# Splitting each load by lanes over SyncE's queue and GpSimd's software queue, 120 lanes instead of 128

**Profiler page.** The page is one execution under the profiler, slowest core; times in us unless marked ns, Lnnn a source line. Parts: engine busy times, 40 slices in busy tenths (PEclk is TensorE's granted clock), DMA queues, the critical chain, the costliest instruction groups (busy, mean ns, idle before and its releaser), DMA issues.

```text
span 167.6 us, 2555 instructions
## 1 busy us (share of the span) xinstructions
PE 157.5 (94%) x376; PEld 62.7 (37%) x376; DVE 127.9 (76%) x136; ACT 118.4 (71%) x767; POOL 50.1 (30%) x55
## 2 busy tenths in 40 slices
PE   7699999999799999999999999999999999999860
PEld 7444444434233343333333334433334333333320
DVE  0068788887678888778888778888878888877792
ACT  3066788867857876677777677788677878668662
POOL 3013223422222343222343222234322234322230
PEclk9999999999999999999999999999999999999997
DMA  4999999999999999999999999999999999999700
GB/s 132 290 290 290 290 291 290 290 290 291 292 272 296 289 292 288 291 288 292 288 290 290 292 286 286 288 291 290 290 290 290 288 290 290 292 291 286 139 0 2
DMA packets 89560, 44.81 MB, mean 267 GB/s; under 512 B 2257, under 2 KB 89553, under 8 KB 89553
## 3 DMA queue, kind: packets, MB, share of 16 engines
q1 hardware_dynamic: 89401, 44.71, 110.8%
q10 hardware_dynamic: 152, 0.02, 0.1%
HBM read 44.71 MB, written 0.01 MB: 267 GB/s over the span
## 4 chain that ended last, share of the span: by engine, by line
issue 59%; POOL 22%; PE 11%; DMA 3%; DVE 2%; POOLq 1%; ACTq 1%; DVEq 0%
POOL products L168 22%; PE y L189 10%; DMA w_lanes<-in_L_rec_W_dram 3%; DVE products L241 1%; POOLq L177 1%; DVE end_products L286 1%; ACTq L317 1%; DVE lane_sums L257 0%; DVE lane_sums L245 0%; POOLq L174 0%; PE end_totals L232 0%; DVE weights L263 0%; DVE end_logits L297 0%; DVE logits L292 0%; DVEq L262 0%
## 5 line engine op out<-in xcount | busy, mean ns | idle before, releaser
L189 PE MATMUL y<-x_ring,weights 120*120 120x512 f32 x336 | 150.6, 607 | 3.5 <-DMA x_ring<-in_r_x_dram 2.1
L304 ACT ACTIVATE products<-products 120x128 f32<-120x128 f32 x378 | 111.2, 295 | 42.4 <-DVE products L241 42.4
L241 DVE TENSOR_TENSOR products<-y,x_ring 120x1024 f32<-120x1024 f32 x84 | 102.9, 1225 | 30.3 <-PE y L189 29.1
L189 PEld LDWEIGHTS y<-x_ring,weights 120*120 120x120 f32 x336 | 55.9, 182 | 93.0 <-issue 46.4
L168 POOL TENSOR_TENSOR products<-products 120x448 f32<-120x448 f32 x42 | 47.7, 1136 | 111.9 <-DVE products L241 111.9
L304 ACT ACTIVATION_READ_ACCUMULATOR products<-products (+1 forms) x378 | 70.6, 187 | 0.0
L245 DVE TENSOR_REDUCE lane_sums<-products 120x448 f32 (+1 forms) x42 | 25.6, 609 | 0.1
L212 PE MATMUL y<-zeros 120*120 120x128 f32 x20 | 4.2, 397 | 1.1 <-DVE zeros L260 1.1
L212 PEld LDWEIGHTS y<-zeros 120*120 120x120 f32 x20 | 4.0, 298 | 1.1 <-DVE zeros L260 1.1
L263 DVE TENSOR_TENSOR weights<-w_lanes,mask 120x120 f32<-120x120 f32 x1 | 0.3, 284 | 5.3 <-DMA w_lanes<-in_L_rec_W_dram 5.3
L206 PEld LDWEIGHTS totals<-batch_ones,lane_sums 120*96 120x96 f32 x12 | 2.0, 163 | 3.1 <-issue 3.1
(11 more groups left out here) (14 smaller groups left out, 2.4 us busy)
## 6 DMA issues: line engine op xcount, KB each, us to landing
x_ring<-in_r_x_dram SPq DMA_DIRECT2D x84, 512.0 KB, 7.3
x_end<-in_r_x_dram SPq DMA_DIRECT2D x2, 240.0 KB, 6.5
x_end<-in_r_x_dram SPq DMA_DIRECT2D x1, 120.0 KB, 4.2
w_lanes<-in_L_rec_W_dram ACTq DMA_DIRECT2D x3, 6.2 KB
x_end<-in_r_x_dram SPq DMA_DIRECT2D x1, 40.0 KB, 4.9
out_dram<-logits SPq DMA_DIRECT2D x1, 6.8 KB
out_dram<-end_logits SPq DMA_DIRECT2D x1, 1.2 KB
out_dram<-end_logits ACTq DMA_DIRECT2D x1, 0.0 KB
```

Source lines behind the costliest of these rows:

```text
L189: return nc.tensor.matmul(into, weights[:, :], moving, start=True, stop=True)
L241: nc.vector.tensor_tensor(products[:, g % PRODS, a:b, :], y[:, (g * STEPS + k) % BUFS, :, :], x_ring[0:LANES, g % RING, a:b, :], ALU.mult) ...
L304: last = nc.scalar.activation(prods[:, j, :], prods[:, j, :], ACT.Copy, accum_out=lane_sums[:, bass.ds(first_sum + j * apart, 1)])
```

**Timings so far.**

- median of 3 runs: 169.98 us (169.37 to 169.98)
- profiled execution: 169.33 us, span in the trace 167.6 us
- TensorE, matmul / weight load: 157.5 us (94%) / 62.7 us (37%)
- VectorE: 127.9 us (76%)
- ScalarE: 118.4 us (71%)
- GpSimd: 50.1 us (30%)
- transfers: 44.81 MB, mean 267 GB/s over the span

**Reference program.**

```python
# r_x: (2048, 40, 128) float32, W: (40, 40) float32
def _L0_rec_ref(x, W):
    F = x.shape[1]
    mask = jnp.triu(jnp.ones((F, F), dtype=x.dtype), k=1)
    gram = jnp.einsum('bfd,bgd->bfg', x, x)
    logit = jnp.einsum('bfg,fg->b', gram, W * mask)
    return logit[:, None]
```

**Modification.** A group is loaded in two parts by lanes instead of two halves by triples. SyncE loads lanes 0 to 63 of all 16 triples, GpSimd issues the load of lanes 64 to 119 of all 16 triples on its own software queue, and lanes 120 to 127 are no longer read. TensorE waits for both parts before a group's first multiplication, where it waited for each half. GpSimd issues group 0's part ahead of the mask, groups 1 to 5 behind it, and from then on group g + 6 between its wait for `multiplied` of group g and its addition for group g. GpSimd's loop is written out.

```diff
--- before.py
+++ after.py
@@ -47,7 +47,7 @@
     CHUNK = CHUNK_GROUPS * G
     EARLY = GROUPS // CHUNK_GROUPS - 1
     LAST = SUMS - EARLY * CHUNK
-    ALL_LANES = 128
+    LOW = 64
     TURN = 2 * G
     assert REST and ROUNDS > 1 and SHARED[-1] == len(ENDS) - 1 and FIRST % 2 == 0
     assert GROUPS % CHUNK_GROUPS == 0 and LAST <= 128 and len(ENDS) <= BUFS
@@ -68,7 +68,7 @@
         w_lanes = sb("w_lanes", [LANES, F])
         mask = sb("mask", [LANES, LANES])
         weights = sb("weights", [LANES, LANES])
-        x_ring = sb("x_ring", [ALL_LANES, RING, G, D])
+        x_ring = sb("x_ring", [LANES, RING, G, D])
         x_end = sb("x_end", [LANES, ENDW, D])
         products = sb("products", [LANES, PRODS, G, D])
         end_products = sb("end_products", [LANES, ENDW, D])
@@ -91,7 +91,8 @@
         mask_ready = sem("mask_ready")
         ones_filled = sem("ones_filled")
         ones_ready = sem("ones_ready")
-        x_loaded = [[sem(f"x_loaded_{s}_{k}") for k in range(STEPS)] for s in range(RING)]
+        x_low_loaded = [sem(f"x_low_loaded_{s}") for s in range(RING)]
+        x_high_loaded = [sem(f"x_high_loaded_{s}") for s in range(RING)]
         end_cleared = sem("end_cleared")
         end_loaded = [sem(f"end_loaded_{i}") for i in range(len(ENDS))]
         y_ready = sem("y_ready")
@@ -116,10 +117,7 @@
                 first_row = (turn * TURN + odd) * LANES
                 rows = x_rows[first_row:first_row + TURN * LANES, :]
                 by_lane = rows.rearrange("(g p) d -> p g d", p=2 * LANES)
-                for k in range(STEPS):
-                    sp.dma_start(x_ring[:, slot, k * STEP:(k + 1) * STEP, :],
-                                 by_lane[0:ALL_LANES, k * STEP:(k + 1) * STEP, :])\
-                      .then_inc(x_loaded[slot][k], 16)
+                sp.dma_start(x_ring[0:LOW, slot, :, :], by_lane[0:LOW, :, :]).then_inc(x_low_loaded[slot], 16)
 
 
             for g in range(GROUPS):
@@ -145,7 +143,14 @@
 
         @block.gpsimd
         def _(pool):
-
+            def load(g):
+                first_row = (g // 2 * TURN + g % 2) * LANES
+                rows = x_rows[first_row:first_row + TURN * LANES, :]
+                pool.dma_start(x_ring[LOW:LANES, g % RING, :, :],
+                               rows.rearrange("(g p) d -> p g d", p=2 * LANES)[LOW:LANES, :, :])\
+                    .then_inc(x_high_loaded[g % RING], 16)
+
+            load(0)
             pool.memset(mask[:, :], 1.0).then_inc(mask_filled, 1)
             pool.memset(batch_ones[:, :], 1.0).then_inc(ones_filled, 1)
             pool.wait_ge(mask_filled, 1)
@@ -162,20 +167,19 @@
             pool.wait_ge(ones_filled, 2)
             pool.affine_select(out=batch_ones[:, :], in_=batch_ones[:, :], compare_op=ALU.is_gt, fill=0.0,
                                base=F, pattern=[[F, K]], channel_multiplier=-1).then_inc(ones_ready, 1)
+            for g in range(1, RING):
+                load(g)
 
             def halve(prods):
 
                 return nc.gpsimd.tensor_tensor(prods[:, :, 0:D // 2], prods[:, :, 0:D // 2], prods[:, :, D // 2:D],
                                                ALU.add)
 
-            for g in range(FIRST):
+            for g in range(GROUPS):
                 pool.wait_ge(multiplied, (g + 1) * STEPS)
+                if g + RING < GROUPS:
+                    load(g + RING)
                 halve(products[:, g % PRODS, ON_ACT:G, :]).then_inc(halved, 1)
-            with pool.Fori(0, ROUNDS) as r:
-                for i in range(RING):
-                    g = FIRST + i
-                    pool.wait_ge(multiplied, (r * RING + g + 1) * STEPS)
-                    halve(products[:, g % PRODS, ON_ACT:G, :]).then_inc(halved, 1)
 
             for i in SHARED[:-1]:
                 a, b = ENDS[i][0] + END_ON_ACT[i], ENDS[i][1]
@@ -191,8 +195,9 @@
             def group(g):
                 for a, b in HEADS:
                     step = g * STEPS + a // STEP
-                    if a % STEP == 0:
-                        pe.wait_ge(x_loaded[g % RING][a // STEP], 16 * (g // RING + 1))
+                    if a == 0:
+                        pe.wait_ge(x_low_loaded[g % RING], 16 * (g // RING + 1))
+                        pe.wait_ge(x_high_loaded[g % RING], 16 * (g // RING + 1))
                     if a % STEP == 0 and step >= BUFS:
 
                         pe.wait_ge(multiplied, step - BUFS + 1)
```

**Effect.** Slower: a run takes 44.2% more time than it did.

The changed kernel took 247.2 us (median of 4 runs, 243.8 to 248.72) where the kernel before took 169.7 us (median of 4 runs). It is 1.442 times as long, 95% interval 1.4326 to 1.4513; this ratio is that of its two faster runs alone (243.8 and 246.18 us). The forecast was 163.5 us, between 161 and 187 us.

The account below looks back on a forecast made before the run. Loads at 290 GB/s bound the kernel; with fewer bytes TensorE would become the limit. The last multiplication would start 8 us earlier, of which 6.5 us were kept: 163.5 us, between 161 and 187 us.

Parts of the forecast that it names:

- At 290 GB/s 41.3 MB take 142.4 us, so TensorE becomes the limit: Group loads: 142.4 instead of 151.9 us, less than TensorE's 144.5 us; last multiplication starts 8 us earlier, 6.5 us kept.
- Eight lanes fewer are a gain: Every group load: leaving out 8 of 128 lanes moves 41.3 MB instead of 44.0 MB over 42 groups.
- GpSimd pays 1.5 us per group, and 0.8 us are left: GpSimd, each group: describing 896 runs takes 1.5 us, with its 1.14 us addition 2.7 of 3.4 us.
- The rival called the strongest: GpSimd's queue needs twice SyncE's time per run, 4.1 us per group; kernel ends at about 190 us; slower had 0.36.
- The 56 lanes may fall on 14 of 16 engines (no change): GpSimd's loads: four lanes on each of 14 transfer engines, which still move as much as before; same had 0.12.
- TensorE's pace: TensorE, inside a half group: weight loads follow each other by 0.43 us, so 336 multiplications need 144.5 us.

**Why the prediction was wrong.**

The main cause: the change makes one transfer write 64 lanes from lane 0, or 56 lanes from lane 64, and written so the transfer engines deliver about 180 GB/s instead of 290, although they are busy all the time. 41.3 MB of group loads at 180 GB/s are 229 us, where 44.0 MB at 290 GB/s were 152 us; the difference of 77 us is nearly the 79.4 us by which the span grew. What shows it is a pair of kernels, one run each, in which SyncE issues the same transfers of 64 lanes by 16 triples from the same source rows: written to lanes 0 to 63 and 64 to 127 they gave 187 GB/s and 256.85 us, both written to lanes 32 to 95 they gave 287 GB/s and 172.38 us (the multiplications then have other data, but the same work).

- **At 290 GB/s 41.3 MB take 142.4 us, so TensorE becomes the limit.** This is the step that failed. The rate was read from transfers that write all 128 lanes, and carried over to transfers that write half of them. TensorE never became the limit: it waited for loads, up to 15.1 us at a time. The Trainium skill, SBUF — State Buffer, Door 1: The DMA port swizzle, says that lanes 0 to 63 reach 8 of the 16 ports by which transfers write. The same page of the Trainium skill, section "Can I just issue two DMAs to hit both halves?", says that two transfers, one at lane 0 and one at lane 64, move only 6% more than one. The rates fit that: 185 GB/s in the changed kernel, with both halves in flight from two queues, and 187 GB/s with both from SyncE; what one half alone moves no run here shows. That section of the Trainium skill also says that one transfer over all 128 lanes is the only way to reach all 16 ports. There the measurement decides: 64 lanes from 32 to 95 moved at 287 GB/s, as fast as 128 lanes within about 1%.
- **Eight lanes fewer are a gain.** This missed by itself, too. The kernel before with 120 lanes instead of 128 and nothing else changed took 198.6 to 227.21 us in four runs, against 169.93 us: at least 29 us more for 6% fewer bytes. The forecast had taken bytes as the measure of a transfer, and here they were not. The Trainium skill, DMA: Bandwidth & Descriptors, Why a DMA increments its semaphore by 16 and not by 1, says that a transfer runs on the largest number of engines up to 16 that divides its slowest dimension on both sides, which makes 15 for 120 lanes, and that each of them ends with one write to the semaphore. The trace agrees: it counts 2,173 packets under 512 bytes where the kernel before has 2,257, one fewer for each of the 84 loads. One engine less would by itself leave some 272 GB/s (an estimate, 15/16 of 290), and 196 to 233 were measured in one execution. What takes the rest, and why the rate climbs, stays open.
- **GpSimd pays 1.5 us per group, and 0.8 us are left.** That GpSimd has room was right, but the size was too high: its queue described the 896 runs in 0.87 us. The 1.5 us were scaled from SyncE's 1.74 us for 1,024 runs, taken for the time of describing, and that was misread. In the kernel before SyncE's first load, with nothing queued ahead of it, took 0.445 us for as many runs (the row stands behind this list). Behind other loads the instruction lasts about as long as its queue takes to move as many bytes: 1.74 us at 290 GB/s, 2.72 us where SyncE alone moved 187 GB/s (512 KB take 1.81 and 2.80 us at these rates). The rival called the strongest, a slow GpSimd and 190 us, was the wrong danger, and its time lay outside the stated range. With the second half of each group's triples from GpSimd, over all 128 lanes, the kernel took 173.06 us against 169.27, at 290 GB/s; so the software queue and the wait for a whole group cost some 4 us together.
- **The 56 lanes may fall on 14 of 16 engines (no change).** The doubt about 56 lanes was sound, its price was not. With both queues writing from lane 32 on, 64 and 56 lanes took 206.32 us at 230 GB/s; 64 and 64 lanes took 173.97 us at 290 GB/s. So the 56 lanes cost 32 us there, with fewer bytes. Whether that is engines without a share or shares that meet on one path stays open. In the changed kernel itself the 56 lanes are not needed for the loss: with 64 and 64 lanes from lanes 0 and 64, SyncE alone moved 187 GB/s, about the 185 there. How much they add was not separated.
- **TensorE's pace.** It was read rightly: 0.43 us from weight load to weight load. In the changed kernel the granted clock falls to 0.87 on average from 60 to 152 us; behind a 7 us pause it is 0.52 and the loads are 0.85 us apart, as at 1.2 GHz instead of 2.4. That is a result of the waiting, not the loss: in this slow stretch the transfers go on at 194 GB/s.

SyncE's loads in the kernel before from 0 to 12 us (ns min/median/max; the shortest is the first load):

```profile
L120 SPq DMA_DIRECT2D x_ring<-in_r_x_dram x8: 445/1664/1813, 0.8 to 10.4; - x8
```

In the kernel before, 290 GB/s was measured only on transfers that span all 128 lanes, since every load of a group did so. The only loads of another span were those of the short end (120 lanes or fewer, 0.6 MB in all), and there the trace held a hint. As they took over from the last group loads, the rate fell to 229 GB/s while the engines stayed busy (share 1.15, against 1.20 from 60 to 152 us):

```profile
154.00:156.00 2.00, 2.00 (x6) 0.73 (x5) 0.84 (x2) 1.84 (x13) 0.00 (x0) 1.00 1.15 229
```

**What to carry to other kernels.**

Before a load is split by lanes, ask which lanes each single transfer writes: keep all 128, or let 64 lie on both sides of lane 64 (32 to 95 gave 287 GB/s, 0 to 63 and 64 to 127 gave 187). Rows that are read and not used may be what keeps the rate: dropping 8 of 128 lanes cost 29 to 57 us here. Where transfer engines are busy in every slice, compare GB/s as well as busy shares, since the share was nearly the same at 185 GB/s (1.15) and at 290 (1.20).

**What was not expected of the hardware.**

- The kernel before with 120-lane loads ran at 196 GB/s early and 233 GB/s late in one execution, and its four runs spread from 198.6 to 227.21 us; with 128 lanes seven runs lay between 169.32 and 170.54 us.
- GpSimd's software queue described 896 runs in 0.87 us, at 185 and at 230 GB/s alike, and 1,024 runs in 0.82 to 0.90 us. SyncE's instruction for 1,024 runs took 0.445 us with nothing queued ahead of it, 1.74 us at 290 GB/s and 4.9 us in the changed kernel: behind other loads its length is a sign of the transfers' pace, not a cost of describing.
- Where both queues were in use at 290 GB/s, GpSimd's loads landed in 8.3 us and SyncE's in 14.5 us, for the same bytes.
